# Logits of a graph attention layer on one core: halves and linear part added on GpSimd, bucket registers loaded one at a time on TensorE

## The chip, the core and the metric

The kernel runs on one core of one Trainium2 chip. The metric is device time in microseconds (us). Before the change it is 2035.88 us, the median of 3 runs (2029.2 to 2039.63).

## The reference

One pre-norm graph attention layer: 6250 nodes and 100000 edges, 128 features, 8 heads of 16. `src` and `dst` are random, the edges come sorted by `dst`.

```python
h = jnp.maximum(_layernorm(x, axis=-1), 0.0)
ni = h[src]; nj = h[dst]
hidden = ni @ ni_w.T + ni_b + (nj @ nj_w.T + nj_b) + (edge_features @ e_w.T + e_b)
hidden = jnp.where(hidden >= 0, hidden, 0.2 * hidden)
attn_logits = jnp.einsum('ehd,hd->eh', hidden.reshape(E, 8, 16), attn_proj)
ex = jnp.exp(attn_logits - seg_max[src])
attn_scores = ex / jax.ops.segment_sum(ex, src)[src]
messages = jnp.concatenate([nj, edge_features], axis=-1) @ msg_w.T + msg_b
agg = jax.ops.segment_sum(messages.reshape(E, 8, 16) * attn_scores[..., None], src)
x = x + agg.reshape(N, 128) @ out_w.T + out_b
```

## The kernel before

The work goes through stages with a barrier between them. `tables` makes the node tables; `edges` makes two rows for each edge (a half of `hidden` with its linear sum by head, and the message) and scatters them to DRAM, sorted by buckets of 128 source nodes; `logits` reads them back; `maxima` does work only where the logits spread too far; `sums` weighs and adds the messages by node; `output` projects. The change is in `logits`, except that `sums` and `maxima` read one of its results in another type.

`logits` goes over 224 groups of 512 edges: 4 tiles (J) of 128 edges, in 2 units (Q) of 2 tiles (K). A unit's edges belong to one bucket of 128 source nodes. Eight buffers (W) are in turn, and `staggered` (L201) writes each engine's program for 8 groups in a loop body: each step of a list `(lag, step)` works on the group that is `lag` behind. The first two rounds (16 groups) are written out with constant addresses; the other 208 groups run in 26 turns of a loop (its end is L214), where addresses that depend on the round are worked out in registers by the sequencer of the engine. A wait is one instruction of the sequencer (L193) or is carried by the next instruction.

For each group, by engine:
- SyncE, `load` (L1103): after the buffer is free it issues two DMAs (L1063, in `load_units`), one for each unit, whose rows it takes from a row table by a load of registers (L1052, one for two groups).
- GpSimd: `node_in_bucket` (L1162) takes the node's place in its bucket twice, in 16 bits for TensorE (`rel_bf`, L1166) and in 32 bits for later stages (`t.rel`, L1169); `keep_line` (L1173, L1174) copies the linear part into `t.logits`.
- TensorE: `spread` (L1113) turns `rel_bf` into a row by 4 matmuls (L1117). ScalarE makes a one-hot matrix of it by two passes (L1149, L1155). Three groups later `hidden` (L1124) multiplies this by the bucket's node table, which is held as three 16-bit parts: 3 matmuls a tile (L1135). In groups of even number a fourth, 32-bit matmul adds the edge's half (L1138); in the others VectorE adds it (L1190).
- The bucket numbers come from SBUF into 4 registers of TensorE's sequencer by one load for two groups (`OfUnits`, L1052), and two snapshots are taken for each group (L1054).
- VectorE: `bend` (L1197) clips and weighs, `head_bends` (L1205) sums each head's 16 numbers, `add_line` (L1212) adds that to the linear part.

The lists that set the order are

```python
staggered(pe, N_IT, [(0, spread), (3, hidden)], W)
staggered(pool, N_IT, [(0, node_in_bucket), (0, keep_line)], W)
staggered(dve, N_IT, [(4, add_half), (5, bend), (6, head_bends), (7, add_line)], W)
```

and the load of the registers, of which every second group starts with one:

```python
def of_group(self, i, u):
    if u % 2 == 0:
        self.engine.load(self.registers, self.row[0:1, ds((i * W + u) * Q, 2 * Q)])
```

Of the kernel before, what the change touches and what calls it, by code (L numbers as in the profile page):

```python
# [23 lines left out]
BF16 = mybir.dt.bfloat16  # L24
# [5 lines left out]
P = 128  # L30
# [74 lines left out]
def gnn_kernel(nc, x, src, dst, edge_attr, w_node, w_edge, w_out, ni_b, nj_b, e_b, msg_b, out_b,  # L105
# [5 lines left out]
    with ExitStack() as whole:  # L111
# [10 lines left out]
        t.unit_bucket_d = nc.dram_tensor("unit_bucket_d", [-(-pl.SU // P) * P], I32).ap()  # L122
# [33 lines left out]
        t.unit_bucket = sb("unit_bucket", [1, pl.SU], I32)  # L156
        t.unit_row = sb("unit_row", [1, pl.SU], I32)
        t.rel = sb("rel", [P, pl.ST])
# [91 lines left out]
def tables(nc, pl, t):  # L250
# [4 lines left out]
    with ExitStack() as ctx:  # L255
# [24 lines left out]
        src_f = t.rel[:, 0:pl.EC]  # L280
# [340 lines left out]
def edges(nc, pl, t):  # L621
# [8 lines left out]
    with ExitStack() as ctx:  # L630
# [82 lines left out]
        with nc.Block() as block:  # L713
            @block.sync
            def _(sp):
# [40 lines left out]
                sp.dma_start(t.unit_bucket[:, :], t.unit_bucket_d[0:pl.SU].rearrange(  # L756
# [301 lines left out]

def load_units(t, engine, starts, units, u, to, first, width, loaded):

    for q in units:
        row = starts[q]
        engine.dma_start(to[:, u, q * K * width:(q + 1) * K * width].rearrange("p (k f) -> p k f", k=K),  # L1063
                     t.rows[ds(row, K * P), first:first + width].rearrange("(p k) f -> p k f", k=K)
                     ).then_inc(loaded[u], 16)


def logits(nc, pl, t):
# [3 lines left out]
    with ExitStack() as ctx:  # L1072
# [3 lines left out]
        def sems(name):  # L1076
# [3 lines left out]
        rel_bf = sb("rel_bf", [P, W, J], BF16)  # L1080
# [8 lines left out]
                   "logit_ready"))  # L1089
        rel_ps = [t.psum[:, u % 4, :] for u in range(W)]  # L1090
# [7 lines left out]
        with nc.Block() as block:  # L1098
# [12 lines left out]
            @block.tensor  # L1111
            def _(pe):
                def spread(i, u):  # L1113
                    pe.wait_ge(rel_ready[u], i + 1)
                    wait_back(pe, away_ready, i, u, 4)
                    for j in range(J):
                        last = nc.tensor.matmul(rel_ps[u][:, j * P:(j + 1) * P],  # L1117
                                                rel_bf[:, u, j:j + 1].to_broadcast([P, P]),
                                                t.ident_bf[:, :], start=True, stop=True)
                    last.then_inc(rel_spread[u], 1)  # L1120

                bucket_of = OfUnits(nc, pe, "bucket", t.unit_bucket, pl.NT - 1)

                def hidden(i, u):  # L1124

                    pe.wait_ge(one_t_ready[u], i + 1)
                    wait_back(pe, bent_ready, i, u, 4)
                    buckets_now = bucket_of.of_group(i, u)
                    for j in range(J):
                        b = buckets_now[j // K]  # L1130
                        to = hid_ps[u][:, j * D:(j + 1) * D]
                        parts = (a_parts[0][:, ds(b * D, D)], a_parts[1][:, ds(b * D, D)],
                                 a_parts[2][:, ds(b * D, D)])
                        for k, part in enumerate(parts):
                            last = nc.tensor.matmul(to, one_t[:, u, j * P:(j + 1) * P], part,  # L1135
                                                    start=k == 0, stop=k == 2 and not on_tensor(u))
                        if on_tensor(u):
                            last = nc.tensor.matmul(to, t.ident[:, :], half[:, u, j * H2:j * H2 + D],  # L1138
                                                    start=False, stop=True)
                    last.then_inc(summed[u], 1)  # L1140

                staggered(pe, N_IT, [(0, spread), (3, hidden)], W)
# [18 lines left out]
            def _(pool):  # L1161
                def node_in_bucket(i, u):  # L1162
                    col = (i * W + u) * J
                    pool.wait_ge(loaded[u], i * (16 * Q) + 16 * Q)
                    wait_used(pool, rel_spread[u], i)
                    nc.gpsimd.tensor_tensor(rel_bf[:, u, :], half[:, u, pl.ID:J * H2:H2],  # L1166
                                            t.tile_base[:, ds(col, J)],
                                            ALU.subtract).then_inc(rel_ready[u], 1)
                    nc.gpsimd.tensor_tensor(t.rel[:, ds(col, J)], half[:, u, pl.ID:J * H2:H2],  # L1169
                                            t.tile_base[:, ds(col, J)],  # L1170
                                            ALU.subtract)
# [7 lines left out]
                staggered(pool, N_IT, [(0, node_in_bucket), (0, keep_line)], W)  # L1179

            @block.vector
            def _(dve):
# [19 lines left out]
                def head_bends(i, u):  # L1202
                    dve.wait_ge(bent_ready[u], i + 1)
                    wait_back(dve, logit_ready, i, u, 4)
                    v.tensor_reduce(bends[:, u % 4, :], bent[:, u, :].rearrange("p (k d) -> p k d", d=HD),  # L1205
                                    AX.X, ALU.add).then_inc(bends_ready[u], 1)

                def add_line(i, u):
                    dve.wait_ge(bends_ready[u], i + 1)
                    dve.wait_ge(line_kept[u], i + 1)  # L1210
                    at = ds((i * W + u) * J * H, J * H)
                    v.tensor_tensor(t.logits[:, at], t.logits[:, at], bends[:, u % 4, :],  # L1212
                                    ALU.add).then_inc(logit_ready[u], 1)

                staggered(dve, N_IT, [(4, add_half), (5, bend), (6, head_bends), (7, add_line)], W)
# [56 lines left out]
def maxima(nc, pl, t):  # L1272
# [5 lines left out]
    with ExitStack() as ctx:  # L1278
# [10 lines left out]
        spread = sb("spread", [P, U, H * P])  # L1289
        new_up = sb("new_up", [P, ST])  # L1290
# [15 lines left out]
        with nc.Block() as block:  # L1306
# [45 lines left out]
            def _(dve):  # L1352
                v = nc.vector
                wide = dve.value_load(t.wide[0:1, 0:1], min_val=0, max_val=1)
                with dve.If(wide):
                    def tile_maxima(i):
                        for u in range(U):
                            tile = i * U + u
                            wait_used(dve, spread_ready[u], i)
                            v.tensor_scalar(barred[:, u, :], t.lane[:, :], t.rel[:, ds(tile, 1)], NEG,  # L1360
# [37 lines left out]
                    def take_off(i):  # L1398
                        for u in range(U):
                            wait_used(dve, one_turned[u], i)  # L1400
                            v.tensor_scalar(one[:, u, :], t.lane[:, :], t.rel[:, ds(i * U + u, 1)],
# [284 lines left out]
```

## Time and profile before

| | us |
|---|---|
| median of 3 runs | 2035.88 |
| the profiled execution, whole | 2038.41 |
| its span, first to last instruction | 2036.6 |
| `tables` and `edges`, to about | 1222 |
| `logits`, first GpSimd step to last VectorE step | 1225.4 to 1652.7 |
| `sums` and `output`, from about | 1675 |

| engine over the span | busy us | share |
|---|---|---|
| TensorE matmuls (PE) | 1748.0 | 86% |
| TensorE weight loads (PEld) | 1341.7 | 66% |
| VectorE (DVE) | 1510.7 | 74% |
| ScalarE (ACT) | 818.4 | 40% |
| GpSimd (POOL) | 1169.5 | 57% |

The engine shares run over stages with different limits, so each stage is read by itself. SyncE (SP) has no row among them: it only runs sequencer work, which is not counted as busy. A name with a "q" behind it (PEldq, SPq) is the sequencer of that engine; register operations (FUSED_REGOPS, ALU_OP), loads of registers (TENSOR_LOAD), waits (EVENT_SEMAPHORE) and DMA issues (DMA_DIRECT2D) run there. Starts are given in us from the start of the span.

### The profile page before, as it was taken

The page shows a single profiled execution, that of the slowest core. Times are in us where ns is not written, and L with a number is a line of the kernel's source. Part 1 is how long each engine was busy: PE and PEld are TensorE (multiplying, and loading weights), DVE is VectorE, ACT ScalarE, POOL GpSimd, SP SyncE. Part 2 cuts the span into 40 slices and gives each one's busy share as a digit, 9 for nine tenths or more (in the row PEclk, how much of TensorE's full clock was granted, in tenths as well). Part 3 has the DMA queues.
Part 4 walks back from the last instruction along what each step waited for, and adds up shares of the span by engine and source line. Part 5 has one row for each costly group of instructions (what it writes and reads, how often), then busy time and mean ns, then how long its engine had stood idle before and what let it go on. Part 6 is the DMA issues. An engine that isn't in the chain of part 4 may idle for free. (4 is left out here: it accounts for less than half of the span.)

```text
span 2036.6 us, 53306 instructions
## 1 busy us (share of the span) xinstructions
PE 1748.0 (86%) x13363; PEld 1341.7 (66%) x13364; DVE 1510.7 (74%) x3883; ACT 818.4 (40%) x1429; POOL 1169.5 (57%) x1711
## 2 busy tenths in 40 slices
PE   0768999999999999999999768888889836888886
PEld 0326777777776766767667547777778735777776
DVE  3647777777777777776777546888888886888887
ACT  0243444444334433443343226676666721222222
POOL 0005777777777777777777752222222205777775
PEclk9998999999999999999999988999999977999999
DMA  4125555655555555555555736666666628777773
GB/s 100 41 88 162 182 187 187 187 187 182 180 188 178 185 185 177 187 176 184 185 177 186 135 120 151 155 153 154 155 153 153 154 56 218 188 192 189 189 192 94
DMA packets 358308, 330.63 MB, mean 162 GB/s; under 512 B 36074, under 2 KB 304684, under 8 KB 358274
## 3 DMA queue, kind: packets, MB, share of 16 engines
q1 hardware_dynamic: 257526, 186.40, 35.6%
q0 software_dynamic: 37632, 112.05, 15.0%
q10 hardware_dynamic: 63116, 31.79, 6.1%
q8 instruction: 14, 0.23, 0.1%
q14 instruction: 20, 0.16, 0.0%
HBM read 208.06 MB, written 122.44 MB: 162 GB/s over the span
## 5 line engine op out<-in xcount | busy, mean ns | idle before, releaser
L790 POOL DMA_INDIRECT sorted_rows<-rows,place x784 | 798.7, 1019 | 258.4 <-issue 196.1
L901 PE MATMUL psum<-w_edge,feat_t 128*128 128x256 f32 x1568 | 481.5, 389 | 0.0
L842 ACT COPY rows<-psum 128x1024 f32<-128x1024 f32 x196 | 198.4, 1012 | 500.2 <-PE psum L907 358.6
L907 PE MATMUL psum<-windows,dst_hot_t 128*128 128x256 bf16 x2352 | 398.2, 277 | 0.0
L1507 PE MATMUL psum<-wm,one_s 128*128 128x136 f32 x1792 | 268.2, 294 | 64.1 <-DVE one_s L1525 34.9
L907 PEld LDWEIGHTS psum<-windows,dst_hot_t 128*128 128x128 bf16 x2352 | 228.2, 97 | 130.2 <-issue 2.8
L1492 POOL TENSOR_TENSOR wm<-msg,wm 128x512 f32<-128x512 f32 x224 | 235.8, 1058 | 121.8 <-ACT wm L1470 63.4
L1507 PEld LDWEIGHTS psum<-wm,one_s 128*128 128x128 f32 x1792 | 225.0, 192 | 107.1 <-issue 103.5
L901 PEld LDWEIGHTS psum<-w_edge,feat_t 128*128 128x128 f32 x1568 | 240.0, 191 | 11.3
L1166 POOL TENSOR_TENSOR rel_bf<-half,tile_base 128x4 bf16<-128x4 f32 x224 | 44.7, 200 | 317.5 <-DMA half<-sorted_rows 317.5
L1135 PE MATMUL psum<-nodes,one_t 128*128 x1792 | 221.5, 220 | 0.0
L1135 PE MATMUL psum<-node_a,one_t 128*128 x896 | 183.9, 222 | 37.6 <-issue 37.6
L1149 ACT ACTIVATE away<-psum,less_p 128x512 bf16<-128x512 f32 x224 | 153.9, 687 | 149.0 <-PE psum L1117 139.0
L1138 PE MATMUL psum<-half,ident 128*128 128x128 f32 x896 | 196.9, 302 | 0.0
L1012 DVE TENSOR_REDUCE rows<-rows 128x32 f32<-128x512 f32 x196 | 133.5, 681 | 60.9 <-ACT rows L842 60.9
L1537 DVE TENSOR_TENSOR nodes<-nodes,psum 128x136 f32 x448 | 131.8, 294 | 55.8 <-PE psum L1507 14.4
L1470 ACT ACTIVATE wm<-shared,less_top 128x32 f32 (+1 forms) x224 | 71.9, 321 | 246.2 <-PE psum L1507 245.1
L832 ACT COPY feat_t<-psum 128x512 f32<-128x512 f32 x196 | 114.7, 585 | 129.9 <-PE psum L859 129.2
L964 DVE TENSOR_TENSOR place<-place_f,pad_off 128x4 int32<-128x4 f32 x196 | 32.6, 166 | 174.3 <-DMA sorted_rows<-rows,place 158.0
L1155 ACT ACTIVATE one_t<-away,ones 128x512 bf16<-128x512 bf16 x224 | 159.2, 711 | 0.0
L1525 DVE TENSOR_TENSOR one_s<-rel,psum 128x512 f32<-128x512 f32 x224 | 152.4, 681 | 7.7 <-issue 7.7
L1197 DVE SCALAR_TENSOR_TENSOR bent<-psum,attn 128x512 f32<-128x512 f32 x224 | 152.6, 682 | 0.0
(178 smaller groups left out, 2906.2 us busy)
## 6 DMA issues: line engine op xcount, KB each, us to landing
half<-sorted_rows SPq DMA_DIRECT2D x448, 140.0 KB, 2.7
feat<-in_edge_attr SPq DMA_DIRECT2D x195, 256.0 KB, 2.8
msg<-sorted_rows ACTq DMA_DIRECT2D x224, 128.0 KB, 3.3
msg<-sorted_rows SPq DMA_DIRECT2D x224, 128.0 KB, 3.5
windows<-dst_table SPq DMA_DIRECT2D x196, 128.0 KB, 2.1
sorted_rows<-rows,place POOLq DMA_INDIRECT x784
dst_table<-bm_out SPq DMA_DIRECT2D x50, 128.0 KB, 1.7
out<-node_a SPq DMA_DIRECT2D x12, 256.0 KB
```

The source lines that it names most:

```text
L790: nc.gpsimd.indirect_dma_start(out=t.rows[:, :], out_offset=bass.IndirectOffsetOnAxis(ap=place[:, u, j:j + 1], axis=0), in_=rows[:, u, j * ...
L842: nc.scalar.copy(rows_view(u), prod_view(u)).then_inc(rows_ready[u], 1)
L901: last = nc.tensor.matmul(to, feat_t[:, u % 2, j * P:(j + 1) * P], t.w_edge[:, :], start=True, stop=not near)
L907: last = nc.tensor.matmul(to, dst_hot_t[:, u % 2, j * P:(j + 1) * P], part, start=False, stop=k == 2)
L1135: last = nc.tensor.matmul(to, one_t[:, u, j * P:(j + 1) * P], part, start=k == 0, stop=k == 2 and not on_tensor(u))
L1138: last = nc.tensor.matmul(to, t.ident[:, :], half[:, u, j * H2:j * H2 + D], start=False, stop=True)
L1149: nc.scalar.activation(away[:, u % 2, :], rel_ps[u], ACT.Abs, bias=t.less_p[:, :]).then_inc(away_ready[u], 1)
L1155: nc.scalar.activation(one_t[:, u, :], away[:, u % 2, :], ACT.Relu, bias=t.ones[:, 0:1], scale=-1.0).then_inc(one_t_ready[u], 1)
L1197: v.scalar_tensor_tensor(bent[:, u, :].rearrange("p (j d) -> p j d", d=D), hid_ps[u].rearrange("p (j d) -> p j d", d=D), 0.0, under(t.bend ...
L1492: nc.gpsimd.tensor_tensor(tiles[:, :, 0:D].rearrange("p j (h d) -> p j h d", d=HD), msg[:, u, :].rearrange("p (j h d) -> p j h d", j=J, d=HD),
L1507: last = nc.tensor.matmul(sum_ps[u][:, (j // K) * WM:(j // K + 1) * WM], one[:, u, j * P:(j + 1) * P], wm[:, u % 4, j * WM:(j + 1) * WM], ...
L1525: v.tensor_tensor(one[:, u, :].rearrange("p (j n) -> p j n", j=J), over(t.rel[:, ds((i * W + u) * J, J)], P), under(lane_ps, J), ALU.is_eq ...
```

## The change

- GpSimd takes the place in the bucket once, in 16 bits, straight into `t.rel`; `rel_bf` is gone. TensorE's `spread` reads it from there, at an address that depends on the round. `sums` reads the 16-bit numbers, and `maxima` makes 32-bit ones of them where it runs.
- GpSimd adds the upper 8 numbers of each head to the lower 8 (`fold`, lag 6), VectorE sums the 8 that are left (lag 7), and GpSimd adds the linear part (`add_line`, lag 8).
- TensorE no longer loads 4 registers ahead of every second `hidden`. In each `hidden`, behind the matmuls of the first and of the third tile, it loads one register for the next group (`AheadOfUnits`). The bucket table is two numbers longer.

The diff, without the lines of `maxima`, `tables` and the sizes of the bucket table:

```diff
@@ -153,9 +153,10 @@
         t.unit_start = sb("unit_start", [P, pl.NT])
         t.node_bias = sb("node_bias", [P, D])
         t.tile_base = sb("tile_base", [P, pl.ST])
-        t.unit_bucket = sb("unit_bucket", [1, pl.SU], I32)
+        t.unit_bucket = sb("unit_bucket", [1, pl.SU + Q], I32)
         t.unit_row = sb("unit_row", [1, pl.SU], I32)
-        t.rel = sb("rel", [P, pl.ST])
+        t.rel_words = sb("rel", [P, pl.ST])
+        t.rel = t.rel_words[:, :].bitcast(BF16)[:, 0:pl.ST]
         t.less_top = sb("less_top", [P, 1])
         t.wide = sb("wide", [1, 1], I32)
         t.w_edge = sb("w_edge", [P, 2 * D])
...
@@ -1056,6 +1057,24 @@
             for q in range(Q)]
 
 
+class AheadOfUnits:
+
+
+    def __init__(self, nc, engine, name, row, most):
+        self.nc, self.engine, self.row, self.most = nc, engine, row, most
+        self.registers = [engine.alloc_register(f"{name}{k}") for k in range(2 * Q)]
+
+    def load(self, i, u, q):
+        self.engine.load([self.registers[(u % 2) * Q + q]],
+                         self.row[0:1, ds((i * W + u) * Q + q, 1)])
+
+    def of_group(self, u):
+        return [self.nc.s_assert_within(
+            self.engine.snap(self.registers[(u % 2) * Q + q]), 0, self.most,
+            skip_runtime_bounds_check_because="a bucket is a count less one")
+            for q in range(Q)]
+
+
 def load_units(t, engine, starts, units, u, to, first, width, loaded):
 
     for q in units:
@@ -1077,7 +1096,6 @@
             return [t.semaphore(f"{name}{u}") for u in range(W)]
 
         half = sb("half", [P, W, J * H2])
-        rel_bf = sb("rel_bf", [P, W, J], BF16)
         away = sb("away", [P, 2, J * P], BF16)
         one_t = sb("one_t", [P, W, J * P], BF16)
         bent = sb("bent", [P, W, J * D])
@@ -1087,6 +1105,7 @@
         summed, half_added, bent_ready, bends_ready, line_kept, logit_ready = map(
             sems, ("hidden_summed", "half_added", "bent_ready", "bends_ready", "line_kept",
                    "logit_ready"))
+        folded = sems("folded")
         rel_ps = [t.psum[:, u % 4, :] for u in range(W)]
         hid_ps = [t.psum[:, 4 + u % 4, :] for u in range(W)]
 
@@ -1115,17 +1134,19 @@
                     wait_back(pe, away_ready, i, u, 4)
                     for j in range(J):
                         last = nc.tensor.matmul(rel_ps[u][:, j * P:(j + 1) * P],
-                                                rel_bf[:, u, j:j + 1].to_broadcast([P, P]),
+                                                t.rel[:, ds((i * W + u) * J + j, 1)].to_broadcast([P, P]),
                                                 t.ident_bf[:, :], start=True, stop=True)
                     last.then_inc(rel_spread[u], 1)
 
-                bucket_of = OfUnits(nc, pe, "bucket", t.unit_bucket, pl.NT - 1)
+                bucket_of = AheadOfUnits(nc, pe, "bucket", t.unit_bucket, pl.NT - 1)
+                for q in range(Q):
+                    bucket_of.load(0, 0, q)
 
                 def hidden(i, u):
 
                     pe.wait_ge(one_t_ready[u], i + 1)
                     wait_back(pe, bent_ready, i, u, 4)
-                    buckets_now = bucket_of.of_group(i, u)
+                    buckets_now = bucket_of.of_group(u)
                     for j in range(J):
                         b = buckets_now[j // K]
                         to = hid_ps[u][:, j * D:(j + 1) * D]
@@ -1137,6 +1158,8 @@
                         if on_tensor(u):
                             last = nc.tensor.matmul(to, t.ident[:, :], half[:, u, j * H2:j * H2 + D],
                                                     start=False, stop=True)
+                        if j % K == 0:
+                            bucket_of.load(i, u + 1, j // K)
                     last.then_inc(summed[u], 1)
 
                 staggered(pe, N_IT, [(0, spread), (3, hidden)], W)
@@ -1162,13 +1185,9 @@
                 def node_in_bucket(i, u):
                     col = (i * W + u) * J
                     pool.wait_ge(loaded[u], i * (16 * Q) + 16 * Q)
-                    wait_used(pool, rel_spread[u], i)
-                    nc.gpsimd.tensor_tensor(rel_bf[:, u, :], half[:, u, pl.ID:J * H2:H2],
+                    nc.gpsimd.tensor_tensor(t.rel[:, ds(col, J)], half[:, u, pl.ID:J * H2:H2],
                                             t.tile_base[:, ds(col, J)],
                                             ALU.subtract).then_inc(rel_ready[u], 1)
-                    nc.gpsimd.tensor_tensor(t.rel[:, ds(col, J)], half[:, u, pl.ID:J * H2:H2],
-                                            t.tile_base[:, ds(col, J)],
-                                            ALU.subtract)
 
                 def keep_line(i, u):
                     nc.gpsimd.tensor_copy(
@@ -1176,7 +1195,20 @@
                         half[:, u, :].rearrange("p (j f) -> p j f", f=H2)[:, :, pl.LIN:pl.LIN + H]
                         ).then_inc(line_kept[u], 1)
 
-                staggered(pool, N_IT, [(0, node_in_bucket), (0, keep_line)], W)
+                def fold(i, u):
+                    pool.wait_ge(bent_ready[u], i + 1)
+                    low, high = (bent[:, u, :].rearrange("p (k d) -> p k d", d=HD)[:, :, k:k + HD // 2]
+                                 for k in (0, HD // 2))
+                    nc.gpsimd.tensor_tensor(low, low, high, ALU.add).then_inc(folded[u], 1)
+
+                def add_line(i, u):
+                    pool.wait_ge(bends_ready[u], i + 1)
+                    pool.wait_ge(line_kept[u], i + 1)
+                    at = ds((i * W + u) * J * H, J * H)
+                    nc.gpsimd.tensor_tensor(t.logits[:, at], t.logits[:, at], bends[:, u % 4, :],
+                                            ALU.add).then_inc(logit_ready[u], 1)
+
+                staggered(pool, N_IT, [(0, node_in_bucket), (0, keep_line), (6, fold), (8, add_line)], W)
 
             @block.vector
             def _(dve):
@@ -1200,19 +1232,13 @@
                                            ALU.mult).then_inc(bent_ready[u], 1)
 
                 def head_bends(i, u):
-                    dve.wait_ge(bent_ready[u], i + 1)
+                    dve.wait_ge(folded[u], i + 1)
                     wait_back(dve, logit_ready, i, u, 4)
-                    v.tensor_reduce(bends[:, u % 4, :], bent[:, u, :].rearrange("p (k d) -> p k d", d=HD),
+                    v.tensor_reduce(bends[:, u % 4, :], bent[:, u, :].rearrange(
+                                        "p (k d) -> p k d", d=HD)[:, :, 0:HD // 2],
                                     AX.X, ALU.add).then_inc(bends_ready[u], 1)
 
-                def add_line(i, u):
-                    dve.wait_ge(bends_ready[u], i + 1)
-                    dve.wait_ge(line_kept[u], i + 1)
-                    at = ds((i * W + u) * J * H, J * H)
-                    v.tensor_tensor(t.logits[:, at], t.logits[:, at], bends[:, u % 4, :],
-                                    ALU.add).then_inc(logit_ready[u], 1)
-
-                staggered(dve, N_IT, [(4, add_half), (5, bend), (6, head_bends), (7, add_line)], W)
+                staggered(dve, N_IT, [(4, add_half), (5, bend), (7, head_bends)], W)
 
 
 def spread_of_logits(nc, pl, t):
```

How the change moves the instructions of TensorE's program in `logits`: first, before the change, an even group's `hidden` up to its second tile, with the `spread` that stands ahead of it (names: `rel_bf` the places in the bucket, `one_t` the one-hot, `nodes` and `node_a` the parts of the node table, `half` the edge's half; ISA is a register operation, waits are not shown).

```order
L1117 MATMUL psum<-ident_bf,rel_bf 128x128 x4
L1052 ISA
L1052 TENSOR_LOAD unit_bucket
L1054 ISA
L1135 MATMUL psum<-node_a,one_t 128x128
L1135 REGISTER_ALU
L1135 MATMUL psum<-nodes,one_t 128x128
L1135 ISA
L1135 MATMUL psum<-nodes,one_t 128x128
L1138 MATMUL psum<-half,ident 128x128
L1135 MATMUL psum<-node_a,one_t 128x128
L1135 MATMUL psum<-nodes,one_t 128x128 x2
```

At an odd group's `hidden` the two rows of L1052 are absent, and there is no L1138. The `spread` ahead of an odd group's `hidden` now:

```order
L1136 ISA
L1136 MATMUL psum<-ident_bf,rel 128x128
L1136 ISA
L1136 MATMUL psum<-ident_bf,rel 128x128
L1136 ISA
L1136 MATMUL psum<-ident_bf,rel 128x128
L1136 ISA
L1136 MATMUL psum<-ident_bf,rel 128x128
L1073 ISA
```

Each of the four matmuls of `spread` now has a register operation ahead of it, and no load stands between `spread` and `hidden`. The `hidden` that follows it, up to its second tile:

```order
L1156 MATMUL psum<-node_a,one_t 128x128
L1156 REGISTER_ALU
L1156 MATMUL psum<-nodes,one_t 128x128
L1156 ISA
L1156 MATMUL psum<-nodes,one_t 128x128
L1068 ISA
L1068 TENSOR_LOAD unit_bucket
L1156 MATMUL psum<-node_a,one_t 128x128
L1156 MATMUL psum<-nodes,one_t 128x128 x2
```

The load stands behind the first tile; the same rows with another L1156 ISA ahead of them come again for tiles three and four. So a group has two loads and twelve register operations, where a pair of groups had one load and thirteen register operations.

On GpSimd the loop had these rows for a group:

```order
L1166 ISA
L1166 TENSOR_TENSOR rel_bf<-half,tile_base 128x4
L1169 REGISTER_ALU
L1169 TENSOR_TENSOR rel<-half,tile_base 128x4
L1174 ISA
L1174 COPY shared<-half 128x32
```

and has these now:

```order
L1188 ISA
L1188 TENSOR_TENSOR rel<-half,tile_base 128x4
L1193 ISA
L1193 COPY shared<-half 128x32
L1202 TENSOR_TENSOR bent<-bent 128x32x8
L1208 ISA
L1208 TENSOR_TENSOR shared<-shared,bends 128x32
```

`fold` (L1202) and `add_line` (L1208) stand behind the group's own two steps and work on earlier groups, so the next group's places in the bucket stand behind them.

## Rows read from the trace of the kernel before

**Rows 1.** Steady stretch, busy us (count): PE, PEld, DVE, ACT, POOL; granted clock; DMA.
```profile
1260.00:1638.00 378.00, 335.42 (x4040) 298.32 (x4040) 330.43 (x707) 261.24 (x404) 99.98 (x605) 1.00 0.62 153
```
**Rows 2.** Waits of the engines in the same stretch (total us, times, longest).
```profile
POOL rel_bf L1166 <- DMA half<-sorted_rows: 276.9, 201, 2.6
...
DVE psum L1190 <- PE psum L1135: 47.1, 96, 1.4
PE psum L1135 <- issue: 36.6, 101, 0.5
```
**Rows 3.** SyncE, same stretch, by line (ns min/median/max, first to last start us).
```profile
L1063 SPq FUSED_REGOPS  x405: 37/37/43, 1260.0 to 1637.9; - x135
L1063 SPq MOVE half<-sorted_rows x405: 29/29/29, 1260.0 to 1638.0; - x135
L1063 SPq DMA_DIRECT2D half<-sorted_rows x404: 542/543/1466, 1260.1 to 1637.2; - x135
...
L1052 SPq TENSOR_LOAD <-unit_row x101: 294/298/311, 1261.5 to 1635.8; - x101
```
**Rows 4.** SyncE's own waits, same stretch: the view's head, with nothing under it.
```profile
engine line waited for: us in total, times, longest us
```
**Rows 5.** TensorE's sequencer in one odd group, 1520.9 to 1521.9 us, by line.
```profile
L193 PEldq EVENT_SEMAPHORE  x2: 51/51/51, 1521.0 to 1521.8; - x2
...
L1054 PEldq FUSED_REGOPS  x1: 84/84/84, 1521.1 to 1521.1; - x1
...
L1135 PEldq FUSED_REGOPS  x3: 37/37/69, 1521.3 to 1521.7; - x3
...
L1135 PEldq ALU_OP  x2: 32/32/32, 1521.2 to 1521.6; - x2
...
L1135 PEld LDWEIGHTS psum<-node_a,one_t x1: 97/97/97, 1521.6 to 1521.6; 128*128 128x128 bf16 x1
```
**Rows 6.** The same in the next even group: its load, by line, then by time.
```profile
L1052 PEldq FUSED_REGOPS  x1: 65/65/65, 1522.7 to 1522.7; - x1
L1052 PEldq TENSOR_LOAD <-unit_bucket x1: 333/333/333, 1522.8 to 1522.8; - x1
...
L1054 PEldq FUSED_REGOPS  x1: 84/84/84, 1523.2 to 1523.2; - x1
...
1523.32 0.10 PEld L1135 LDWEIGHTS psum<-node_a,one_t 128*128 128x128 bf16 x1 [0.56 <-issue]
```
**Rows 7.** The turn of TensorE's loop, 1523.9 to 1524.5 us.
```profile
L214 PEldq ALU_OP  x1: 32/32/32, 1524.0 to 1524.0; - x1
...
L193 PEldq EVENT_SEMAPHORE  x1: 51/51/51, 1524.5 to 1524.5; - x1
```
**Rows 8.** Nearest rows for the new pieces, whole span, by line or group.
```profile
L718 SPq TENSOR_LOAD <-window_base x196: 262/269/505, 153.4 to 1184.8; - x196
...
L1166 POOLq FUSED_REGOPS  x208: 55/55/66, 1253.5 to 1641.5; - x104
...
L1492 POOL TENSOR_TENSOR wm<-msg,wm 128x512 f32<-128x512 f32 x224 | 235.8, 1058 | 121.8 <-ACT wm L1470 63.4 <-DMA msg<-sorted_rows 51.9
...
L1525 DVE TENSOR_TENSOR one_s<-rel,psum 128x512 f32<-128x512 f32 x224 | 152.4, 681 | 7.7 <-issue 7.7
...
L928 DVE TENSOR_TENSOR dst_hot<-dst_rel,lane_bf 128x512 bf16<-128x512 bf16 x196 | 135.8, 693 | 15.9 <-issue 15.8
```
**Rows 9.** Two stretches with gaps on TensorE; then weight loads at the lower clock.
```profile
100.00:140.00 40.00, 28.59 (x89) 10.79 (x87) 17.62 (x58) 19.41 (x87) 0.00 (x0) 1.00 0.28 95
1150.00:1180.00 30.00, 18.05 (x86) 12.15 (x85) 10.16 (x29) 4.51 (x8) 18.92 (x19) 0.77 0.86 127
...
1230.85 0.10 PEld L1135 LDWEIGHTS psum<-node_a,one_t 128*128 128x128 bf16 x1 [0.21 <-issue]
...
1234.07 0.58 PEld L1117 LDWEIGHTS psum<-ident_bf,rel_bf 128*128 128x128 bf16 x4
...
1235.89 0.47 PEld L1117 LDWEIGHTS psum<-ident_bf,rel_bf 128*128 128x128 bf16 x4
```

More of the change, by code:

```diff
@@ L121, in gnn_kernel @@
         t.rows = nc.dram_tensor("sorted_rows", [E + K * P, pl.ROW], F32).ap()
-        t.unit_bucket_d = nc.dram_tensor("unit_bucket_d", [-(-pl.SU // P) * P], I32).ap()
+        t.unit_bucket_d = nc.dram_tensor("unit_bucket_d", [-(-(pl.SU + Q) // P) * P], I32).ap()
         t.unit_row_d = nc.dram_tensor("unit_row_d", [-(-pl.SU // P) * P], I32).ap()
@@ L279, in tables @@
         meta_f = sb("meta_f", [META, 2, 2, GROUP])
-        src_f = t.rel[:, 0:pl.EC]
+        src_f = t.rel_words[:, 0:pl.EC]
         src_i = sb("src_i", [P, pl.EC], I32)
@@ L755, in _ @@
                     "(a n) -> a n", a=1)).then_inc(units_loaded, 16)
-                sp.dma_start(t.unit_bucket[:, :], t.unit_bucket_d[0:pl.SU].rearrange(
+                sp.dma_start(t.unit_bucket[:, :], t.unit_bucket_d[0:pl.SU + Q].rearrange(
                     "(a n) -> a n", a=1)).then_inc(units_loaded, 16)
@@ L1289, in maxima @@
         spread = sb("spread", [P, U, H * P])
+        rel = sb("rel_m", [P, ST])
+        rel_wide = sem("rel_wide")
         new_up = sb("new_up", [P, ST])
@@ L1355, in _ @@
                 with dve.If(wide):
+                    v.tensor_copy(rel[:, :], t.rel[:, :]).then_inc(rel_wide, 1)
+                    dve.wait_ge(rel_wide, 1)
                     def tile_maxima(i):
@@ L1359, in tile_maxima @@
                             wait_used(dve, spread_ready[u], i)
-                            v.tensor_scalar(barred[:, u, :], t.lane[:, :], t.rel[:, ds(tile, 1)], NEG,
+                            v.tensor_scalar(barred[:, u, :], t.lane[:, :], rel[:, ds(tile, 1)], NEG,
                                             ALU.not_equal, ALU.mult).then_inc(barred_ready[u], 1)
@@ L1400, in take_off @@
                             wait_used(dve, one_turned[u], i)
-                            v.tensor_scalar(one[:, u, :], t.lane[:, :], t.rel[:, ds(i * U + u, 1)],
+                            v.tensor_scalar(one[:, u, :], t.lane[:, :], rel[:, ds(i * U + u, 1)],
                                             None, ALU.is_equal).then_inc(one_ready[u], 1)
```

## The prediction

> **What bounds the kernel now.** I read the busy time by stretch first, for the steady part of `logits`, 1260 to 1638 us [rows 1]. SyncE issued 404 DMAs there [rows 3], so it holds 202 groups, and a group takes 378/202 = 1.87 us. TensorE (335 of 378 us), VectorE (330) and the weight loads (298) all look nearly full, and none is. The view of waits says what each lacks [rows 2]: GpSimd waits 276.9 us for the DMA of `half`, 201 times, that is in every group; VectorE waits 47.1 us for TensorE; TensorE sits 36.6 us before the first matmul of an even `hidden` with "issue", which means that no other engine held it up.
>
> So the next question is what holds the DMA. SyncE has no busy time in the table, so I asked for its lines and its own waits. Its DMA issues began 377.1/403 = 0.936 us apart [rows 3], twice that is 1.87 us, the pace of a group. And its view of waits is empty for the whole stretch [rows 4]: it never waited for a buffer. Its own instructions for a pair of groups are 4 x (0.543 + 0.037 + 0.029) + 0.298 = 2.73 us, and the 1.0 us that is left of the 3.74 is the spacing between some twenty small instructions. **SyncE's instruction stream sets the pace of `logits`**; everything else follows it with a few tenths to spare. Relief for VectorE or TensorE can therefore give back nothing here, and the question becomes whether an engine gets slower than 1.87 us a group.
>
> **TensorE's sequencer.** That engine is TensorE, but not its array. A register operation, a load of registers and a wait all run on the sequencer that also hands out the matmuls. In one odd group [rows 5] it starts a wait at 1521.0, the snapshots at 1521.1, and the five address operations from 1521.2 to 1521.7; the next wait starts at 1521.8. Five starts in 0.5 us are 0.125 us a step, while the operations themselves last 32 to 69 ns, 42 ns in the mean: each takes its own time and about 0.08 us. The matmuls between them cost the sequencer nothing that shows. The next load [rows 6] starts at 1522.8 and the operation behind it at 1523.2: 0.333 us and about 0.06 us. During it nothing is handed out, and the weight load behind it comes after an idle 0.56 us.
>
> Before the change this fits. A pair of groups has 4 waits of 0.11 us, 13 register operations of about 0.12 us and one load of 0.39 us: 2.4 us against a pace of 3.74. That is why the sequencer is early in an odd group (operation at 1521.1, its matmul's weight load at 1521.6 [rows 5]).
>
> **The change, part by part, for each of the 208 groups of the loop** (GpSimd's register operation at its first step, which only the loop has, came 208 times [rows 8]).
>
> 1. Waits: two, 2 x 0.11 = 0.21 us, as before.
> 2. `hidden`: snapshots and five address operations, as before: 0.084 + 0.064 + 0.143 of their own and 6 x 0.08 = 0.77 us.
> 3. `spread`: its address now depends on the round, so four register operations are new. The trace has none of this form; between 37 and 69 ns each I take 50, with 0.08 of spacing: 4 x 0.13 = 0.52 us.
> 4. Addresses of the two loads: 2 x (0.05 + 0.06) = 0.22 us.
> 5. Two loads in place of half a one. The load of four registers took 0.333 us [rows 6]. For one register, SyncE's rows stand 0.298 for four against 0.269 for one [rows 3, 8], so I take 0.303: 2 x (0.303 + 0.06) = 0.73 us. Bounds: 0.269 and 0.333.
> 6. The loop's turn, from 1524.0 to 1524.5 [rows 7], for eight groups: 0.06 us.
>
> The sum is 2.51, say 2.50 us a group, against SyncE's 1.87. **TensorE's sequencer becomes the bound**, at (2.50 - 1.87) x 208 = 131 us more. The first 16 groups have constant addresses and so lack steps 3, 4 and 6, which leaves about 1.7 us: SyncE's pace stays there.
>
> The array doesn't add to it: the weight loads kept it busy 298.32/202 = 1.48 us a group [rows 1], less than 2.50, and in front of a late sequencer nothing queues up. The waits at the head of `spread` and `hidden` don't either, since what they wait for is then made two groups ahead.
>
> The rest of the change has its cover in the slower pace. GpSimd drops one step of 0.2 us and gains `fold`, half the elements of a 1.06 us product [rows 8], so 0.53 to 1.06 us, and `add_line`, bounded by 0.2 us and that same 1.06. Even with the upper ends, some 2.5 us a group with its two old steps, it would only draw level with TensorE; with the likely ends it needs about 1.2 us. Behind `fold`'s wait for VectorE stands the next group's place in the bucket, for which TensorE waits; VectorE finished that group's `bend` about two groups earlier. SyncE's `line_kept` comes later by the same, with eight buffers in hand. VectorE loses half of each sum and all of `add_line`; it was waiting for TensorE anyway [rows 2], so that is worth nothing. At the stage's end the last group goes through GpSimd twice more, under 1 us. In `sums` the comparison now reads a 16-bit input: 0.681 us as it is, 0.693 where both inputs are 16-bit [rows 8], so within 3 us over 224 either way, and I take nothing.
>
> Sum against the profiled execution: 2038.4 + 131 = 2169 us. The runs' median lies 2.5 us lower, so I say 2168 us, 6.5% slower.
>
> **Bounds.** With the six new register operations at 37 ns and loads at 0.269 us a group takes 2.35 us, +100 us, 2138. With 69 ns, loads at 0.333 and 0.01 us more of spacing on each of the 16 steps it takes 2.84, hardly likely together; half of that way, 2.67, gives +167 us, 2205.
>
> **The rivals.**
>
> *The loads hide between the matmuls, as the change's words say; no change.* If a load only had to be finished before its registers are used, the sequencer would need 2.50 - 0.73 = 1.77 us, below SyncE's pace, and the time stays at 2038 us. For it: the sequencer was about 0.5 us early in the odd group [rows 5], more than one load. Against it: being early is a store that a stream must earn, and the steps of the group add up to more than the pace however early it starts; and the load did stop the stream for 0.4 us [rows 6]. Chance 0.09. By the Trainium skill ("TensorE: Matmul & The Clock Gate", section "Architectural detail: the array is 16× 32×32, not 1× 128×128") TensorE's queue is 64 deep where other engines have 8. By that rule a single load of a third of a microsecond should vanish behind queued matmuls; the trace shows the early start that it speaks of, yet no queue shortens a stream that is too long.
>
> *Faster: the reliefs count after all.* TensorE's 36.6 us of "issue" [rows 2] and VectorE's shorter work come off the path. The place is the first matmul of each even `hidden`, and the time at most 2038 - 37 = 2001 us. It decides if SyncE can issue faster than it did: an issue that took 0.543 us would have to shrink when the engines behind it free buffers earlier. For it: TensorE and VectorE are 89% and 87% busy. Against it: SyncE never waited, and its issues took 542 to 543 ns from the least to the median [rows 3, 4]. Chance 0.04. By the Trainium skill ("Perfetto Trace Analysis", section "Identifying the Most-Contended Engine") the engine with the highest occupancy is the one to relieve first; by that rule VectorE and TensorE are the right address, and the time would fall. The occupancies agree with it, the empty list of SyncE's waits does not.
>
> *Slower still: the clock falls.* TensorE's work now comes with gaps. In one stretch with gaps it was granted 0.77 of full speed, in another, at 71% busy, all of it [rows 9]. At the lower of its two levels, 1.2 against 2.4 GHz, an even `hidden` took 3.22 us (1230.85 to 1234.07), and from there to the end of the next odd one and its `spread` the pair took about 5.5 us [rows 9]. If that lasted all through, a group would take 2.75 us, or 3.15 if the odd group can't make up for it: 2220 to 2305 us. Against it: the gaps here are some tenths of a microsecond, like those of the stretch that kept the full clock. Chance 0.07.
>
> **How the numbers follow.** 0.78 for the forecast, 0.09 hidden loads, 0.04 faster, 0.07 lower clock, and 0.02 for a slowdown by something else. About 0.5% is what a measurement of this kernel can tell from no change: slower 0.78 + 0.07 + 0.02 = 0.87, same 0.09, faster 0.04. The range is the forecast's bounds, 2138 to 2205, widened a little for the clock in part of the stage: 2135 to 2212.
>
> **What would show it.** Right: the steady part of `logits` at about 2.5 us a group; two loads a group of about 0.3 us; SyncE waiting for buffers; weight loads waiting for "issue" in several places of every group, in `spread` too; VectorE under 60% busy. Wrong: 1.87 us a group with SyncE's waits still empty (loads hidden); steps much shorter than 0.12 us; a granted clock below 0.95 in the steady part; GpSimd named as the one that TensorE waits for.

## The result and the profile after

The changed kernel takes 2182.27 us, the median of 4 runs (2179.38 to 2188.45), against 2034.7 us for the kernel before, now the median of 4 runs: a ratio of 1.073, 95% interval 1.0694 to 1.0766. The profiled execution took 2182.01 us, its span is 2180.3. The forecast was 2168 us in a range of 2135 to 2212.

The steady part first, in the stretch of [rows 1] and in two parts of the later stage (the columns are those of rows 1):

```profile
1260.00:1638.00 378.00, 335.54 (x2912) 261.78 (x2911) 184.37 (x364) 188.96 (x292) 175.65 (x583) 0.95 0.46 111
1500.00:1608.00 108.00, 94.23 (x835) 71.75 (x833) 53.29 (x105) 53.40 (x83) 50.16 (x166) 1.00 0.45 110
1608.00:1700.00 92.00, 82.89 (x707) 65.82 (x707) 44.69 (x89) 46.37 (x72) 41.78 (x141) 0.91 0.45 110
```

TensorE's matmuls are "busy" for 335.5 us, as before (335.4), and did 2912 instead of 4040 pieces of work: the busy time of a matmul engine says little of its pace. VectorE fell to 49%. Groups by line in the same stretch show the pace and GpSimd's new work:

```profile
L1202 POOL TENSOR_TENSOR bent<-bent 128x256 f32<-128x256 f32 x146 | 105.3, 721 | 202.3 <-DVE bent L1229 202.3
L1229 DVE SCALAR_TENSOR_TENSOR bent<-psum,attn 128x512 f32<-128x512 f32 x146 | 99.2, 680 | 0.0
...
L1208 POOL TENSOR_TENSOR shared<-shared,bends 128x32 f32 x145 | 36.4, 251 | 0.0
```

146 groups in 378 us are 2.59 us a group, where it was 1.87. `fold` takes 0.721 us and `add_line` 0.251; GpSimd is busy 175.65/146 = 1.20 us a group and waits for VectorE the rest. SyncE's own waits, an empty list before [rows 4]:

```profile
SPq L1082 <- DVE psum L1222: 91.2, 71, 1.9
SPq L1082 <- PE psum L1159: 13.6, 11, 1.5
```

and those of the other engines, same stretch:

```profile
POOL bent L1202 <- DVE bent L1229: 202.3, 73, 3.2
DVE psum L1222 <- PE psum L1156: 194.0, 73, 3.1
ACT away L1172 <- PE psum L1136: 189.3, 137, 2.7
PEld psum L1156 <- issue: 77.2, 291, 0.4
PE psum L1156 <- issue: 33.9, 125, 0.3
PEld psum L1136 <- issue: 4.7, 17, 0.3
```

Read as a chain: SyncE waits for buffers, GpSimd for VectorE, VectorE and ScalarE for TensorE, and TensorE for nobody ("issue"), 291 times in 146 groups in `hidden`. What it does meanwhile is in its sequencer's lines:

```profile
L1136 PEldq FUSED_REGOPS  x580: 46/46/60, 1262.1 to 1636.3; - x194
...
L1156 PEldq FUSED_REGOPS  x438: 42/42/74, 1260.4 to 1637.8; - x146
L1156 PEldq ALU_OP  x292: 32/32/36, 1260.3 to 1637.6; - x146
...
L1068 PEldq FUSED_REGOPS  x292: 46/46/89, 1260.6 to 1637.9; - x146
L1068 PEldq TENSOR_LOAD <-unit_bucket x292: 296/300/314, 1260.7 to 1638.0; - x146
...
L1073 PEldq FUSED_REGOPS  x146: 84/84/88, 1260.1 to 1636.6; - x146
...
L194 PEldq EVENT_SEMAPHORE  x291: 51/51/51, 1260.0 to 1636.5; - x146
```

Their own durations are 12 register operations, two waits and two loads, 1.3 us a group; the rest of the 2.59 is the spacing behind each. From a wait to the next step it took 0.106 us in the median and 0.109 in the mean, so hardly any wait held this sequencer up. All 17 turns of its loop in the stretch, eight groups each, took 20.75 to 20.76 us; before the change they varied from 14.70 to 15.95 us. Where that shows on the array is seen in the weight loads by time (start, duration), an even `hidden` and then an odd one:

```profile
1522.26 0.10 PEld L1156 LDWEIGHTS psum<-node_a,one_t 128*128 128x128 bf16 x1 [0.20 <-issue]
...
1522.50 0.31 PEld L1159 LDWEIGHTS psum<-half,ident 128*128 128x128 f32 x2
1522.95 0.10 PEld L1156 LDWEIGHTS psum<-node_a,one_t 128*128 128x128 bf16 x1
...
1523.55 0.30 PEld L1159 LDWEIGHTS psum<-half,ident 128*128 128x128 f32 x2
1523.85 0.10 PEld L1156 LDWEIGHTS psum<-node_a,one_t 128*128 128x128 bf16 x1
...
1524.00 0.30 PEld L1159 LDWEIGHTS psum<-half,ident 128*128 128x128 f32 x2
1524.58 0.47 PEld L1136 LDWEIGHTS psum<-ident_bf,rel 128*128 x4 [0.28 <-issue]
1525.27 0.10 PEld L1156 LDWEIGHTS psum<-node_a,one_t 128*128 128x128 bf16 x1 [0.22 <-issue]
1525.36 0.24 PEld L1156 LDWEIGHTS psum<-nodes,one_t 128*128 128x128 bf16 x2
1526.02 0.10 PEld L1156 LDWEIGHTS psum<-node_a,one_t 128*128 128x128 bf16 x1 [0.42 <-issue]
...
1526.92 0.10 PEld L1156 LDWEIGHTS psum<-node_a,one_t 128*128 128x128 bf16 x1 [0.40 <-issue]
```

Within the even `hidden`, with its 32-bit matmuls, the weight loads sit 0.14 us behind the first tile and not at all behind the third, where the loads of registers stand; in the odd one they sit 0.42 and 0.40 us. By the Trainium skill ("TensorE: Matmul & The Clock Gate", section "Architectural detail: the array is 16× 32×32, not 1× 128×128") TensorE's queue is 64 deep. The trace agrees that an even `hidden` works off queued matmuls during a load; it saves no time for the group.

The books close: `logits`, from its first to its last instruction, went from 427.3 to 577.5 us, +150.2, which is 208 x (2.59 - 1.87). What lies behind it went from 383.9 to 377.7 us, and what lies ahead is 0.4 us shorter; together +143.6, and the spans differ by 2180.3 - 2036.6 = 143.7.

### The profile page after: what moved, and what is told of

Read it like the earlier page. It is cut to its first block and busy times, and to the rows that moved or that the text cites. A ratio compares the mean times of both kernels' runs of the same rounds, so it can differ in the third digit from the quotient of the medians.

```text
span 2180.3 us, 54388 instructions
## 1 busy us (share of the span) xinstructions
PE 1883.5 (86%) x13363; PEld 1411.8 (65%) x13364; DVE 1428.4 (66%) x3659; ACT 817.5 (37%) x1429; POOL 1332.8 (61%) x1935
## 5 line engine op out<-in xcount | busy, mean ns | idle before, releaser
L1202 POOL TENSOR_TENSOR bent<-bent 128x256 f32<-128x256 f32 x224 | 161.6, 721 | 289.7 <-DVE bent L1229 289.4
L1222 DVE TENSOR_TENSOR psum<-psum,half 128x512 f32<-128x512 f32 x112 | 78.3, 699 | 308.8 <-PE psum L1156 308.8
L1156 PE MATMUL psum<-nodes,one_t 128*128 x1792 | 267.1, 226 | 0.0
L1156 PE MATMUL psum<-node_a,one_t 128*128 x896 | 197.7, 227 | 59.6 <-issue 48.9
L1159 PE MATMUL psum<-half,ident 128*128 128x128 f32 x896 | 211.5, 320 | 0.0
L1156 PEld LDWEIGHTS psum<-node_a,one_t 128*128 128x128 bf16 x896 | 88.9, 99 | 121.8 <-issue 112.9
L1156 PEld LDWEIGHTS psum<-nodes,one_t 128*128 128x128 bf16 x1792 | 154.9, 99 | 19.6
```

The source lines that it names most:

```text
L1202: nc.gpsimd.tensor_tensor(low, low, high, ALU.add).then_inc(folded[u], 1)
```

## The experiments

The theory: a stream of sequencer instructions sets the pace of `logits`, SyncE's before the change (1.87 us a group) and TensorE's after it, and the steps of a stream add up. The times of "before" beside which the runs stand are 2033.85, 2031.86 and 2034.96 us in the three sets of runs (E1 to E4; E5 to E7 and E9; E8 and E10 to E12). Paces are the mean distance of `bend` over groups 20 to 210.

### Parts undone and parts alone

**E1**, the change with `spread` at a fixed address again:

```diff
-   t.rel[:, ds((i * W + u) * J + j, 1)].to_broadcast([P, P]),
+   rel_bf[:, u, j:j + 1].to_broadcast([P, P]),
...
```

> The changed kernel, but GpSimd again writes the 16-bit places into a buffer at a fixed address (and the 16-bit copy for later), so the four register operations ahead of the matmuls of spread are gone; the loads between the matmuls and the adds on GpSimd stay. If TensorE's sequencer is the bound, its stream loses about 0.50 of 2.59 us a group, 2.09 against SyncE's 1.87: 208 x 0.22 = 46 us over the time before, about 2080 us. If the adds on GpSimd are the bound, the time stays at 2182 or rises, since GpSimd has one step of 0.2 us more. If only the loads count, it also stays near 2182.

Measured: 2074.9 us, ratio 1.0198 (1.0179 to 1.0216), 2.086 us a group. The four register operations of `spread` cost the changed kernel 2.592 - 2.086 = 0.51 us a group.

**E2**, the change with the four registers loaded at the head of every second `hidden` again:

```diff
-   bucket_of = AheadOfUnits(nc, pe, "bucket", t.unit_bucket, pl.NT - 1)
+   bucket_of = OfUnits(nc, pe, "bucket", t.unit_bucket, pl.NT - 1)
...
-   if j % K == 0:
-       bucket_of.load(i, u + 1, j // K)
```

> The changed kernel, but TensorE loads its four bucket registers at the head of every second hidden, as before; spread keeps its moving address, GpSimd keeps the adds. Sequencer theory: two loads with their addresses, 0.97 us, leave each group and half a load of 0.52 us comes back, 2.59 - 0.97 + 0.26 = 1.88 us, level with SyncE: 2035 to 2060 us. If GpSimd is the bound: 2182 us. If the moving address of spread alone makes it slow: 2182 less little.

Measured: 2032.74 us, ratio 0.9986 (0.9974 to 0.9998), 1.880 us a group. The two loads and their addresses are the larger part: without them the whole loss is gone, with the sums still on GpSimd. The time is 2 us below the forecast's range.

**E3**, the kernel before with `fold` and `add_line` on GpSimd alone:

```diff
-   staggered(pool, N_IT, [(0, node_in_bucket), (0, keep_line)], W)
+   staggered(pool, N_IT, [(0, node_in_bucket), (0, keep_line), (6, fold), (8, add_line)], W)
...
-   staggered(dve, N_IT, [(4, add_half), (5, bend), (6, head_bends), (7, add_line)], W)
+   staggered(dve, N_IT, [(4, add_half), (5, bend), (7, head_bends)], W)
```

> The kernel before with only the adds moved to GpSimd (fold and add_line, VectorE sums 8 of 16 numbers). Sequencer theory with SyncE as the bound before: no change, 2030 to 2042 us, although VectorE does a quarter less work. If VectorE was the bound before: about 2038 - 30 us or less, near 2000. If the chain VectorE, GpSimd, VectorE is what slows the changed kernel: up to 2182 us.

Measured: 2029.55 us, ratio 0.9973 (0.9961 to 0.9986), 1.853 us a group. The moved sums are worth 4 us, most of it behind `logits` (see the end). So the way over GpSimd is not what slows the changed kernel.

**E4**, the kernel before with the two loads between the matmuls alone:

```diff
...
+   if j % K == 0:
+       bucket_of.load(i, u + 1, j // K)
```

> The kernel before with only the two loads of one register between the matmuls of each group. Sequencer theory: the same stream as the changed kernel without the four operations of spread, 2.09 us a group, so about 2080 us and equal to the run with the fixed address within 10 us. If loads hide between matmuls: 2035 us, or down to 2000 us if TensorE's wait at the head of an even hidden was the bound before.

Measured: 2081.12 us, ratio 1.0219 (1.0201 to 1.0236), 2.086 us a group.

**E8**, the kernel before with the moving address of `spread` alone (E1's edit the other way).

> The kernel before with the moving address of spread alone (16-bit place in the bucket, one GpSimd step fewer). Theory: TensorE's sequencer needs about 1.82 us a group, SyncE 1.87, so no change, 2030 to 2045 us. Rival (four register operations add their 0.52 us to the pace): about 2140 us.

Measured: 2042.1 us, ratio 1.0031 (1.0016 to 1.0046), 1.884 us a group: within the 0.5% that stand for no change, though the interval lies above 1. A turn of TensorE's loop took 15.07 to 15.09 us every time, the same 1.884 us a group as in E12 below, where SyncE is relieved; so TensorE's stream had just become the longer one.

So the parts don't add up as times. Alone, the loads add 0.22 us a group and the moving address 0.02; together 0.72. As a stream they nearly do: the sequencer's 1.3 us of before take in 0.5 of `spread` and come level with SyncE's 1.87, and once that slack is used, each further step costs its full length. From start to start in the changed kernel, the two loads with their addresses take 0.99 us a group; in E8 the half load takes 0.25, so E8's 1.884 would become 2.62, and 2.592 was measured.

### Which engine sets the pace

**E5**, the kernel before with SyncE loading its rows in every group instead of every second:

```diff
-   if u % 2 == 0:
-       self.engine.load(self.registers, self.row[0:1, ds((i * W + u) * Q, 2 * Q)])
+   if u % 2 == 0 or every:
+       self.engine.load(self.registers, self.row[0:1, ds((i * W + u // 2 * 2) * Q, 2 * Q)])
...
-   starts = rows_of.of_group(i, u)
+   starts = rows_of.of_group(i, u, True)
```

> The kernel before, but SyncE loads its row registers in every group instead of in every second one (the same four numbers again). If SyncE's instruction stream sets the pace of the logits stage, 0.33 + 0.10 us for each pair are paid in full: 0.21 us a group, 224 x 0.21 = 47 us, about 2081 us. If TensorE, VectorE or the transfers set it, no change: 2034 us.

Measured: 2070.12 us, ratio 1.0192 (1.0174 to 1.0209), 2.016 us a group, and SyncE's list of waits is empty again. A longer SyncE stream is a slower kernel. The size was off: +0.15 us a group, not 0.21. SyncE's loads in it, by line:

```profile
L1052 SPq TENSOR_LOAD <-unit_row x148: 295/301/313, 1260.1 to 1559.1; - x148
L1052 SPq FUSED_REGOPS  x55: 60/60/60, 1262.0 to 1554.7; - x55
```

The second load of a pair brought no address operation of its own (55 for 148 loads), so it added about 0.3 us to a pair, 0.15 to a group.

**E6**, the kernel before with ScalarE issuing the second DMA of each group:

```diff
-   load_units(t, sp, starts, range(Q), u, half, 0, H2, loaded)
+   load_units(t, sp, starts, range(0, Q, 2), u, half, 0, H2, loaded)
...
-   staggered(act, N_IT, [(0, distance), (1, one_hot)], W)
...
+   load_units(t, act, starts, range(1, Q, 2), u, half, 0, H2, loaded)
...
+   staggered(act, N_IT, [(0, load), (3, distance), (4, one_hot)], W)
```

> The kernel before, but ScalarE issues the second of the two DMAs of each group. If SyncE set the pace, the next bound is TensorE with its wait for the registers, (335.4 + 36.6) / 202 = 1.84 us a group against 1.87: 6 us less, 2020 to 2032 us. If ScalarE can't carry the issues beside its two passes, it becomes the bound, up to 1.3 + 0.8 us a group: 2034 to 2080 us. If neither, 2034 us.

Measured: 1972.55 us, ratio 0.9706 (0.969 to 0.9722), 1.592 us a group. That SyncE was the bound holds; my next bound did not. I had taken TensorE's 335 us of matmuls and its "issue" [rows 1, 2] for work; they were stretched by waiting. The stretch 1260 to 1560 us, columns as in rows 1:

```profile
1260.00:1560.00 300.00, 299.75 (x3777) 278.55 (x3775) 300.00 (x661) 244.81 (x379) 93.25 (x567) 1.00 0.68 180
```

and SyncE's waits in it:

```profile
SPq L1063 <- DVE psum L1198: 93.2, 95, 1.0
```

SyncE now waits for VectorE, which is busy all 300 us. Its 330.43 us for 202 groups in [rows 1] were 1.64 us a group, a little above the 1.592 now, as two of its instructions overlap slightly when the second needn't wait: that was the next floor.

**E9**, the kernel before with a pair of waits, both met long before, ahead of each of the twelve matmuls of `hidden` over the node table:

```diff
+   pe.wait_ge(rel_ready[u], i + 1)
+   pe.wait_ge(one_t_ready[u], i + 1)
    last = nc.tensor.matmul(to, one_t...
```

> The kernel before with twelve more waits on TensorE in each hidden, ahead of each of its matmuls, all of them already met: no load, no address, no other engine is touched. If the sequencer's total of small steps is what counts, 12 x 0.106 us a group bring its stream from about 1.30 to 2.57 us a group: 208 x 0.70 + 16 x 0.6 = 155 us more, about 2190 us. If only loads of registers stop the stream, or queued matmuls cover small steps, no change: 2034 us.

Measured: 2248.96 us, ratio 1.1073 (1.1054 to 1.1091), 2.822 us a group. Steps that wait for nothing and touch no data slow the kernel by a tenth, so the stream is what counts. The waits by line and the stretch 1300 to 1800 us:

```profile
L1136 PEldq EVENT_SEMAPHORE  x1272: 51/51/51, 1260.1 to 1559.8; - x182
```

```profile
1300.00:1800.00 500.00, 443.77 (x3542) 330.95 (x3541) 289.62 (x619) 228.70 (x353) 88.32 (x532) 0.90 0.42 102
```

1272 waits in 300 us are twelve for each of 106 groups: one of each pair is an instruction of its own, the other is carried by the instruction behind it. I had counted 0.106 us for each and 1.30 us for all else. From start to start the twelve took 1.42 us a group, 0.118 each (0.126 where two stand in a row), and the rest of the stream 1.40, against 1.32 from the median steps of before: the program also has one register operation more in a group than before. The size of the steps was off, not the mechanism. The granted clock was 0.90 here, and the sum of the steps leaves little for it.

**E10**, the whole change with E6's split.

> The whole change, with ScalarE issuing the second DMA of each group. Theory (the sequencer of TensorE sets the pace of the changed kernel): relief of SyncE is worth nothing here, 2.59 us a group as before, 2175 to 2190 us. Rival (part of the changed kernel's pace comes from data that SyncE brings too late): toward 2120 us.

Measured: 2178.31 us, ratio 1.0695 (1.0665 to 1.0725), 2.592 us a group as in the change without it. What gave 3% before the change gives nothing after it: the bound is no longer SyncE.

### With SyncE relieved

**E12**, the change without its two loads (E2), with E6's split.

> The whole change except the two loads (four registers ahead of every second hidden, as before), with ScalarE issuing the second DMA of each group. It differs from the kernel with relieved SyncE and moved sums by the moving address of spread alone. Theory (the steps of TensorE's sequencer add up): 0.21 + 0.78 + 0.52 + 0.25 + 0.06 = 1.82 us a group, 1.82 to 1.88 measured, 2015 to 2030 us. Rival (a moving address is hidden unless a load of registers stands beside it): 1.50 to 1.55 us a group, 1945 to 1955 us.

Measured: 2026.6 us, ratio 0.9961 (0.9948 to 0.9973), 1.884 us a group. SyncE's waits and the weight loads' in 1260 to 1560 us:

```profile
SPq L1082 <- DVE psum L1226: 69.6, 80, 1.1
SPq L1082 <- PE psum L1157: 56.9, 80, 1.1
```

```profile
PEld psum L1154 <- issue: 46.4, 80, 0.7
```

SyncE waits in every group, and the pace is still 1.884: TensorE's stream alone sets it, and a turn of its loop takes 15.07 to 15.08 us every time. Beside E11, which lacks the moving address (and has GpSimd's second copy of the place in the bucket), that address costs 60 us.

**E11**, the split of E6 and the sums of E3.

> The kernel before with ScalarE issuing the second DMA of each group, and with the sums moved to GpSimd; the registers are loaded as before, four ahead of every second hidden. Theory (with SyncE relieved VectorE was the bound at 1.59 us a group, and with the sums moved the weight loads are, at 1.48): 1.50 to 1.55 us a group, 1945 to 1955 us. Rival (the gain from 1972 to 1946 us came from loading the registers behind matmuls and not from the sums): about 1972 us.

Measured: 1967.02 us, ratio 0.966 (0.964 to 0.968), 1.583 us a group. The forecast missed, and the result is near the rival's: `logits` is 2.2 us shorter than in E6. E7 shows what was left.

**E7**, E11 with the four registers loaded once for two groups, behind the matmuls of the third tile of the even group, for the next pair (two sets of registers):

```diff
...
+   if u % 2 == 0 and j == K:
+       bucket_of.load(i, u + 2)
...
```

> The kernel before with three things: ScalarE issues half of the DMAs, GpSimd does the adds, and TensorE loads the four registers for the next two groups once in two groups, behind the third tile's matmuls of the even group. The sequencer's stream stays at about 1.3 us a group, SyncE's falls to about 1, so TensorE's matmuls bound it: 335.4 / 202 = 1.66 us a group, 208 x 0.21 = 44 us less, about 1990 us. If SyncE was not the bound, 2034 us; if ScalarE's issues bound it, 2034 to 2080 us.

Measured: 1945.59 us (1942.7 to 1947.33), ratio 0.9576 (0.956 to 0.9593), 1.499 us a group; of all kernels here it is the fastest. It was forecast at about 1990 us, by TensorE's 335.4 us of matmuls, which were stretched by waiting, as in E6. The two side by side, E11 and then E7, 1260 to 1560 us:

```profile
1260.00:1560.00 300.00, 290.96 (x3790) 276.26 (x3789) 240.84 (x475) 245.55 (x380) 257.72 (x948) 1.00 0.73 181
```

```profile
1260.00:1560.00 300.00, 300.00 (x4004) 290.77 (x4004) 254.11 (x501) 259.12 (x400) 272.15 (x998) 1.00 0.74 188
```

E11's waits name the difference, and E7's list has no such lines:

```profile
PEld psum L1136 <- issue: 17.1, 48, 0.4
PE psum L1136 <- issue: 9.0, 48, 0.2
```

In E11 weight loads are busy 276 us and sit 17 us before an even `hidden`, 0.36 us each time, which is the load of registers at its head. That happens 48 times in 190 groups, in every second pair, and makes 0.09 us a group, the distance between 1.583 and 1.499. In E7 that load runs while matmuls are queued, and weight loads fill 97% of the time. So the idea of the change, a load between matmuls, works once SyncE is relieved and the stream is short enough; the moved sums are then needed too, as VectorE's 1.59 us (E6) lies above 1.50. That second half is argued: the split with the moved load and without the moved sums wasn't run.

## Why the prediction was right, and where it missed

- **What bounds the kernel.** SyncE's stream before (E5, E6), TensorE's sequencer after (E9, E10, E12), as forecast.
- **The sum.** Mean times from one start to the next in the changed kernel, with the forecast in brackets: waits 0.22 (0.21), `hidden` 0.81 (0.77), `spread` 0.52 (0.52), addresses of the loads 0.22 (0.22), two loads 0.77 (0.73), loop turn 0.06 (0.06); together 2.59 (2.51, used as 2.50). `hidden` and the loads are the terms that were mis-sized: 208 groups times 0.09 us are 19 us too little in `logits`. The own duration of a one-register load was right (0.300 measured, 0.303 taken); the spacing behind it was 0.06 on the estimate and 0.08 measured. The 2.4 us for a pair of groups before left out the loop's turn; the median steps with it come to 2.65. And 2169 less 2.5 is nearer 2167 than the 2168 given.
- **`sums`.** I took no change, from the 16-bit comparison. The comparison indeed stayed (680 against 681 ns), yet what lies behind `logits` became 6.2 us shorter, for another reason (below). It hid a third of the first miss.
- **Loads that hide.** They hide on the array in even groups and save nothing, since the stream is too long; E4 and E7 show both sides of that condition.
- **Relief of VectorE and TensorE.** That of VectorE was worth next to nothing with SyncE as it was (E3); that of TensorE wasn't run by itself. By the Trainium skill ("Perfetto Trace Analysis", section "Identifying the Most-Contended Engine") the engine with the highest occupancy comes first, and TensorE's headroom is judged by its weight loads, beside its share of peak arithmetic, and not by the busy time of its matmuls. The second half agrees with the trace: E7 ends where weight loads fill 97%. The first doesn't: E3 relieved VectorE, one of the fullest, for 0.3%, and E6 an engine that has no row in the table of busy time for 2.9%.
- **The clock.** It fell a little, to 0.95 in the stretch of [rows 1], just at the mark that I had named as a sign against the forecast. It cost nothing that shows: 835 matmuls in 108 us at a granted 1.00 and 707 in 92 us at 0.91 are 7.73 and 7.68 per us, and the turn of the loop kept its 20.75 us. The array had time to spare.
- **GpSimd.** 1.20 us a group as estimated, and never named as what TensorE waits for.
- **A sign that hardly came.** Weight loads were to wait for "issue" in `spread` too: they did so 17 times in 146 groups, against 291 times in `hidden`.

## What to carry to other kernels

An engine's sequencer is an engine of its own: count its register operations, waits, register loads and DMA issues per turn, each with its spacing, and compare that sum to the pace; the table of busy time shows none of it. A part that costs nothing alone may only be using slack that the next part needs, so add up streams and not times. Take a load out of the head of a step and put it behind queued matmuls, but one load for many registers (four took 0.333 us, one 0.300), and only after finding which stream is the longest.

## What the runs showed beyond that

All kernels with the sums on GpSimd (the change, E1 to E3, E7, E10 to E12) take 377.1 to 378.5 us behind `logits`, those without 382.1 to 384.0, in code that is the same in E3 and the kernel before. The 16-bit comparison is not the reason: E8 has it and takes 384.0. Of the kernel before, one turn of VectorE's loop in `sums` by time:

```profile
1870.69 0.69 DVE L1525 TENSOR_TENSOR one_s<-rel,psum 128x512 f32<-128x512 f32 x1 [0.30 <-issue]
```

the same in E3:

```profile
1863.08 0.69 DVE L1533 TENSOR_TENSOR one_s<-rel,psum 128x512 f32<-128x512 f32 x1 [0.19 <-issue]
```

and E3's groups by line, from 1640 us on, beside VectorE's 7.7 us of "issue" before [rows 8]:

```profile
L1515 PE MATMUL psum<-wm,one_s 128*128 128x136 f32 x1792 | 267.0, 292 | 58.2 <-DVE one_s L1533 28.7 <-POOL wm L1500 24.3
...
L1533 DVE TENSOR_TENSOR one_s<-rel,psum 128x512 f32<-128x512 f32 x224 | 152.4, 681 | 4.7 <-issue 4.7
```

The turn of VectorE's loop is 0.11 us shorter, 3 us over the stage, and GpSimd's steps are closer at two of the eight groups of a turn, by 0.12 and 0.11 us, which makes about 6. Why the same turn is longer in one program than in another was not settled; VectorE's program ahead of it is shorter with the sums moved, and where the loop comes to lie may be it, but no run tests that.
